# Row numbers out of a one-hot table: one reduction and a copy in place of a tree of additions

## What was changed

The six additions in place and the last one, which wrote the 32-bit row numbers, are replaced by one reduction over the table's 50 candidates, which writes floating-point numbers into `idx1`, and a copy of them into the 32-bit row numbers. `idx1` is a buffer of 128 x 8 x 16 floats that an earlier piece of the same tile's ranking (`pair_values`, `pair_rows`) has used up by then.

```diff
                 heads = row_groups(g)[k]
                 m, lo = len(heads), heads[0]
                 table = hot[:, 0:m, :, :]
-                for n, far in ((25, 25), (12, 12), (6, 6), (3, 3), (1, 1), (1, 2)):
-                    yield from after(nc.vector.tensor_tensor(table[:, :, 0:n, :], table[:, :, 0:n, :],
-                                                  table[:, :, far:far + n, :], ALU.add))
                 numbers = row_i[:, g % AHEAD, :].rearrange("p (h j) -> p h j", j=TOP)[:, lo:lo + m, :]
-                nc.vector.tensor_tensor(numbers, table[:, :, 0, :], table[:, :, 24, :], ALU.add
-                                        ).then_inc(row_i_ready, 1)
+                yield from after(nc.vector.tensor_reduce(idx1[:, 0:m, :], table.rearrange("p h c j -> p h j c"),
+                                                         AX.X, ALU.add))
+                nc.vector.tensor_copy(numbers, idx1[:, 0:m, :]).then_inc(row_i_ready, 1)
                 yield
```

## The computation

```python
def _pk(x, Wq_pk, pk_keys):
    b, n, _ = x.shape
    q = (x @ Wq_pk).reshape(b, n, P, HEADS, DIM_KEY).transpose(2, 0, 1, 3, 4)
    sim = jnp.einsum('pbnhd,pkhd->pbnhk', q, pk_keys)
    scores, idx = jax.lax.top_k(sim, PK_TOPK)
    idx0 = idx[0]
    idx1 = idx[1] * NUM_KEYS
    index = (idx0[..., :, None] + idx1[..., None, :]).reshape(b, n, HEADS, PK_TOPK * PK_TOPK)
    score = (scores[0][..., :, None] + scores[1][..., None, :]).reshape(b, n, HEADS, PK_TOPK * PK_TOPK)
    final_scores, pk_idx = jax.lax.top_k(score, FINAL_TOPK)
    final_indices = jnp.take_along_axis(index, pk_idx, axis=-1)
    ...
ind = indices + offsets[None, None, :, None]
k = jnp.einsum('bnhk,bnhkd->bnhd', kv_scores, keys_table[ind])
v = jnp.einsum('bnhk,bnhkd->bnhd', kv_scores, values_table[ind])
```

## The kernel as it stood

| | |
|---|---|
| time, median of 3 runs | 5097.32 us |
| time of the profiled execution | 5087.73 us |
| its span | 5085.9 us |
| TensorE busy | 3511.5 us (69%) |
| VectorE busy | 3762.7 us (74%) |
| ScalarE busy | 2934.4 us (58%) |
| GpSimd busy, all of it indirect DMAs | 3619.5 us (71%) |
| indirect DMAs | 3552, 1019 ns each in the mean |
| granted TensorE clock, mean | 0.759 |

### Its profile

How to read it: one execution, slowest core, us unless ns; L and a number is a source line. 1 busy time by engine, 2 the same in 40 slices (tenths; PEclk the granted TensorE clock), 3 DMA queues, 4 the chain that set the end, 5 groups by cost and what they waited for, 6 DMA issues and landing times.

```text
span 5085.9 us, 64584 instructions
## 1 busy us (share of the span) xinstructions
PE 3511.5 (69%) x15254; PEld 2116.2 (42%) x15254; DVE 3762.7 (74%) x13089; ACT 2934.4 (58%) x7650; POOL 3619.5 (71%) x3558
## 2 busy tenths in 40 slices
PE   4244454558768866777878776767777766678877
PEld 2122232335445534444545444434544433345555
DVE  5697769996787688878788589777878788754422
ACT  4367536675565566675576367576576444455543
POOL 0277777777766677777777777777777777777771
PEclk7555565568868867868879877978978878889955
DMA  4244425442332353243243344243233222222210
GB/s 121 65 134 131 107 68 138 112 123 83 96 101 67 87 134 109 79 130 90 78 113 85 94 116 129 74 128 97 77 105 93 64 64 69 69 71 76 70 53 16
DMA packets 218764, 472.42 MB, mean 93 GB/s; under 512 B 75716, under 2 KB 88708, under 8 KB 217348
## 3 DMA queue, kind: packets, MB, share of 16 engines
q1 hardware_dynamic: 104726, 235.27, 16.8%
q0 software_dynamic: 113664, 233.01, 16.6%
HBM read 447.96 MB, written 20.05 MB: 92 GB/s over the span
## 4 chain that ended last, share of the span: by engine, by line
PE 27%; DVE 21%; POOL 21%; issue 17%; ACT 12%; DMA 1%; SPq 0%; DVEq 0%; POOLq 0%; ACTq 0%
POOL rows L758 21%; ACT rows L910 7%; PE wide L1704 4%; PE acc L1632 4%; PE small L1735 3%; PE small L1720 3%; PE s_bank L1644 3%; DVE e_ring L1183 3%; PE wide L1713 2%; DVE wide L1136 2%; DVE hot_f L1347 1%; PE m_bank L1655 1%; PE wide L1567 1%; DVE nmax L1469 1%; PE wide L1683 1%
## 5 line engine op out<-in xcount | busy, mean ns | idle before, releaser
L758 POOL DMA_INDIRECT rows<-in_tables,row_i x3552 | 3619.1, 1019 | 1371.7 <-issue 1368.6
L910 ACT ACTIVATE rows<-rows,weight 128x128 f32<-128x128 f32 x3552 | 1059.6, 390 | 54.2 <-DMA rows<-in_tables,row_i 54.1
L1632 PE MATMUL acc<-e_ring,t_ring 128*128 128x384 f32 x1408 | 683.0, 571 | 21.7 <-issue 16.6
L1183 DVE SCALAR_TENSOR_TENSOR e_ring<-m_bank,e_ring 128x384 f32<-128x384 f32 x704 | 388.5, 552 | 266.2 <-ACT e_ring L852 138.6
L1704 PE MATMUL wide<-k_t,q_t 64*128 64x512 f32 (+3 forms) x960 | 493.5, 636 | 74.6 <-issue 60.4
L1735 PE MATMUL small<-rows,ident 128*128 128x128 f32 x2688 | 474.7, 350 | 98.2 <-DVE rows L1455 97.6
L1644 PE MATMUL s_bank<-turned_parts,select 128*128 128x384 bf16 x1728 | 438.0, 368 | 146.8 <-ACT e_ring L852 146.0
L1655 PE MATMUL m_bank<-turned_parts,select 128*128 128x384 bf16 x640 | 233.5, 365 | 426.8 <-DVE e_ring L1183 425.1
L1735 PEld LDWEIGHTS small<-rows,ident 128*128 128x128 f32 x2688 | 457.6, 264 | 129.9 <-issue 128.3
L1469 DVE TENSOR_REDUCE nmax<-wide 128x1 f32<-128x256 f32 (+8 forms) x288 | 236.3, 821 | 312.1 <-PE wide L1707 302.0
L1720 PEld LDWEIGHTS small<-k_and_v,prob_t 128*128 128x128 f32 x2880 | 425.7, 225 | 78.7 <-issue 52.8
(11 more groups left out here) (216 smaller groups left out, 6127.3 us busy)
## 6 DMA issues: line engine op xcount, KB each, us to landing
arena<-bc_rows SPq DMA_DIRECT2D x192, 384.0 KB
c_ring<-bc_rows SPq DMA_DIRECT2D x192, 384.0 KB
rows<-in_tables,row_i POOLq DMA_INDIRECT x3552
t_ring<-in_dense_tables SPq DMA_DIRECT2D x176, 256.0 KB
bc_rows<-bc_f SPq DMA_DIRECT2D x48, 384.0 KB
arena<-in_x SPq DMA_DIRECT2D x11, 1024.0 KB, 8.7
arena<-in_x SPq DMA_DIRECT2D x3, 896.0 KB, 12.4
out<-out_s SPq DMA_DIRECT2D x36, 32.0 KB
```

What stands on the lines that cost most here:

```text
L758: nc.gpsimd.indirect_dma_start(rows[:, i % SLOTS, j, :], None, tables, bass.IndirectOffsetOnAxis(ap=row_i[:, g % AHEAD, at:at + 1], axis=0 ...
L910: last = nc.scalar.mul(rows[:, at, j, :], rows[:, at, j, :], weight[:, g % AHEAD, h, j:j + 1])
L1183: nc.vector.scalar_tensor_tensor(e, m_bank[:, 0:CH], CUT, e, ALU.is_gt, ALU.mult).then_inc(masked, 1)
L1632: nc.tensor.matmul(acc[:, 0:CH], t_ring[:, part % TABLE_SLOTS, done % TABLE_PART, :], e_ring[:, done % E_SLOTS, :], start=(c == 0), stop=( ...
```

## Measured

New time over old: 1.0176, so slower.

| | before | after |
|---|---|---|
| time, median of 6 runs each | 5096.79 us | 5178.23 us (5170.27 to 5184.56) |
| ratio to before, 95% interval | | 1.0176 (1.016 to 1.0191) |
| span of the profiled execution | 5085.9 us | 5178.3 us |
| VectorE busy | 3762.7 us | 3932.1 us |
| GpSimd's indirect DMAs, busy | 3619.1 us | 3580.1 us |

The kernel became 1.8% slower. The last two rows hold the whole of it: the gathers themselves became 39 us shorter, and GpSimd was idle 132 us longer, together 93 us of a span that grew by 92.4.

A forecast was written before the change was run, and what follows sets the result against it. GpSimd's gathers were taken to bound the kernel where the change acts. Gathers shortened by 13 us, against 5 to 8 us added where GpSimd waits, gave 5090 us, 8 times in 10 within 5066 to 5122.

The forecast's parts named there:

- in the gather-bound stretch that is absorbed: From 2000 to 4490 us gathers fill 2473 of 2490 us; the sum's extra 1 us per table costs nothing there.
- a dozen tables lie, so up to 15 us come through: From 1250 to 2000 us GpSimd waits some 72 us; a dozen tables there cost up to 15 us, 5 to 8 counted.
- about 4 us: Length of the new sum over a full table; with gap and copy some 1 us more for each of 66.
- The gathers made shorter, 13 us: Without the tree's additions stretching gathers beside them, about 0.2 us per table, some 13 us over 66 tables, are saved.
- The strongest way to the other side: Long sum blocks scan steps and delays buffer-freeing folds: 0.6 us more per table, 5135 us; slower by over 0.5% had 0.17.

## Afterwards

### Why the prediction was wrong

It forecast 5090 us, no change that matters; the change cost 1.8%. **The main cause: the reduction with its copy occupies VectorE 4.77 us for a full table where the tree took 3.23 us, and VectorE's planned stream, with the work of TensorE and ScalarE tied to it, falls behind; in three stretches that stream, not the gathers, sets the pace. There GpSimd stands still, since the folds that free its buffers come later. Its idle time grew by 132 us, against 39 us by which the gathers became shorter.** That occupied time does it is shown from both sides: an unused reduction put ahead of the whole tree (5.20 us per table) took the kernel to 1.0217 of the time before, and two additions ahead of a reduction of 13 candidates (3.15 us per table) to 0.9988.

- *The step that failed: "in the gather-bound stretch that is absorbed", so that at most 15 us come through.* GpSimd issuing without a pause was taken as proof that VectorE had time to spare. It showed only that the four buffers had not run out. How near they were is seen at GpSimd's 881st gather, the first of a head: fold and sum of the head that held its buffer, and the gather (start, duration), first of the kernel before:

```profile
1387.18 1.22 DVE L1455 TENSOR_TENSOR rows<-rows 128x1024 f32<-128x1024 f32 x1
1388.79 1.95 PE L1735 MATMUL small<-rows,ident 128*128 128x128 f32 x16
...
1398.27 0.94 POOL L758 DMA_INDIRECT rows<-in_tables,row_i  x1 [0.30 <-issue]
```

  and of the kernel after:

```profile
1415.29 1.23 DVE L1453 TENSOR_TENSOR rows<-rows 128x1024 f32<-128x1024 f32 x1
...
1416.75 1.95 PE L1733 MATMUL small<-rows,ident 128*128 128x128 f32 x16
...
1419.50 0.94 POOL L758 DMA_INDIRECT rows<-in_tables,row_i  x1 [27.31 <-issue]
```

  Before, the buffer was free at 1390.74 us, 7.5 us ahead of the gather. With the change GpSimd had issued the 880 gathers up to there 6 us sooner, but the same fold came 28 us later: VectorE had fallen behind with the tables made since 209 us, while GpSimd lost no more than some 3 us to waits, at 1118 us. Then it stood still for 27 us. With the reduction only in the first nine tiles' tables GpSimd stood still for 17 us at that gather, though its whole time, 1.0013 of that before (interval 0.9998 to 1.0028), does not show it. With the reduction only in 24 tables made, in the kernel before, while GpSimd had no wait, the kernel took 1.0039 of the time before. So part of the time is absorbed, but not all: over the whole change 169 us of VectorE's busy time came, 92 us of span.
- *Where GpSimd waits, "a dozen tables lie, so up to 15 us come through".* The sum stopped at the stretch from 1250 to 2000 us, the only one that waited much before, and of the 15 us it took 5 to 8 without giving a reason. The waits from 2940 to 3250 us and from 4050 to 4300 us came to 46 and 24 us, where there had been 4 and 1 us, and those from 1250 to 2100 us grew by 60 us, from 72 to 132 us. Two stretches just short of waiting were not seen. With the reduction only in the 36 tables made in and around the first two of these stretches and after 3930 us the kernel took 1.0084 of the time before, more than with either other part of the tables, 24 each.
- *The size of the sum, "about 4 us", some 1 us more per table.* It measured 4.47 us, and 1.54 us more per table from start to end. The bounds, 1.19 and 1.77 ns per element, had the strided fold's as the upper one, and the reduction came to 1.86 ns, above it. A smaller miss than the first.
- *The gathers made shorter, 13 us.* The direction held, and no gather beside the reduction is stretched, as forecast from the folds. In the timeline of the kernel after, start and duration:

```profile
2783.37 4.47 DVE L1347 TENSOR_REDUCE idx<-hot_f 128x48 f32<-128x2400 uint16 x1
2784.33 0.94 POOL L758 DMA_INDIRECT rows<-in_tables,row_i  x1 [0.30 <-issue]
2785.58 0.94 POOL L758 DMA_INDIRECT rows<-in_tables,row_i  x1 [0.30 <-issue]
2786.83 0.94 POOL L758 DMA_INDIRECT rows<-in_tables,row_i  x1 [0.30 <-issue]
```

  Beside the tree's additions of two inputs a gather took 1.23 us, from 2722.51 us in the trace before. The Trainium skill, page "GPSIMD Engine Reference", section "1. Specifications", says that GpSimd's way into SBUF contends with VectorE instructions that have two SBUF inputs; the traces agree in part, 1.23 us against 0.94 us beside the reduction. The prediction put the 1.23 us beside the tree's first, longest addition; that was misread. The first addition of that tree had ended by then:

```profile
2721.54 0.77 DVE L1347 TENSOR_TENSOR hot_f<-hot_f 128x1200 uint16<-128x1200 uint16 x1
```

  The gather beside it, from 2721.26 us, took 0.94 us; the stretched one lay beside the shorter additions that follow. The gain over the whole kernel was 39 us against 13 us forecast, but not all of it is the tree's: with the whole tree kept and an unused reduction ahead of it the gathers were 21.5 us shorter too. If that part is common to both kernels, some 17 us are left for the tree; how it splits was not taken apart.
- *The strongest way to the other side, 5135 us: the long sum lets nothing in between and delays the folds.* The delayed folds are what happened, at 1.4 us of span for each of the 66 full tables and not 0.6; the unbroken instruction is at most a small part of why. Cut into three of 1.59 us the reduction cost more, 1.0225 of the time before, and GpSimd was still idle 1492.5 us, against 1371.7 us before and 1503.9 us with the one reduction.

The sum across the table took 1.86 ns per element, stepping 16 numbers of 2 bytes, 32 bytes, from element to element; a reduction along the contiguous direction of the same kind of table took 1.14 ns. The Trainium skill, page "SBUF — State Buffer", section "Door 1: The DMA port swizzle (why `[64,N]` ≈ `[32,N]`)", says that SBUF is read in lines of 16 bytes and that each access that crosses into a new line pays. The traces agree in direction, 1.86 ns against 1.14 ns; that this rule is the reason is not shown.

### What to carry to other kernels

An engine that never pauses is not proof that the engine feeding it has slack: between them lie buffers, and a delay shows only once they have run out: here 27 us of standing still at 1391 us, for tables made from 209 us on. Look at the other side: when each buffer came free against when it was next used. In the trace before, the buffer that ran out at 1391 us with the change had come free only 7.5 us ahead of its use; a stream that falls 28 us behind uses that up. And count a reduction along a strided direction by a strided row, with the copy and its gap added, before it takes the place of a tree of additions, the longest of which took 0.65 ns per element added (775 ns for 1200).

### What the runs showed of the hardware that was not expected

A strided reduction of 16-bit numbers (1.86 ns per element, steps of 32 bytes) is no cheaper than one of 32-bit numbers with steps of 512 bytes (1.77 ns); the contiguous one of 16-bit numbers took 1.14 ns. Reductions of 624, 800 and 2400 strided elements took 1.27, 1.59 and 4.47 us: 2.04, 1.99 and 1.86 ns per element, so the price falls only a little with the length.
